# Three causal-mask units written into PSUM by ScalarE, and the weight-square products spread over other gaps of TensorE

## The chip, the core and the metric

The kernel runs on one core of a Trainium2 chip. The metric is the device time of one execution in microseconds (us). The kernel before was run three times: 105.04, 105.14 and 105.75 us, median 105.14 us. One further execution was profiled.

## The reference

Two batches of 256 tokens with 256 features pass through one layer in float32. Each stage adds to x: a causal cross attention with 16 heads of 16 features over the first 256 rows of a context, a causal self attention with one head of width 1024, and a feed-forward network whose weights are rounded to three values and whose activations to 8 bits. Cut to what matters here:

```
sm = einsum('nlhd,nshd->nlhs', q, k) / sqrt(16)      # cross attention, 16 heads
sm = where(triu(ones(L, S), k=1), -inf, sm)          # key after query: masked
p  = softmax(sm);  x = x + (p @ v) @ Wo.T + bo
scores = (xn @ w_q.T) @ (xn @ w_k.T).T / sqrt(1024)  # self attention, xn = layernorm(x)
x = x + softmax(causal(scores)) @ (xn @ w_v.T) @ w_o.T
x = x + bitlinear_ffn(layernorm(x))
```

In the self attention the kernel never forms queries and keys of width 1024. It forms A = w_q^T w_k, a 256 x 256 matrix, once, and likewise one matrix for w_v and w_o.

## The kernel before, in words

Everything is held in SBUF after one load of each input. The five engines run instruction lists that are written out by hand, and each list is executed in its order; semaphores join them. There is no planner.

**Cross attention, first pass (L1).** To subtract each row's maximum before the exponential, the scores are computed once with queries on the partitions. A batch has six *units* (L1_UNITS, L277), each of 128 queries x 1024 scores in two PSUM banks. For each unit TensorE first writes the causal mask into PSUM as a product of an identity with the 128 x 128 tile mask16 (l1_masks, L714 to L725), then adds the score products (l1_scores, L727 to L742); VectorE then takes the maxima of the two banks (maxima, L1185 to L1193) and so frees them. In batch 1 only two pairs of banks are used (l1_slot, L330), so unit u cannot be begun before VectorE has drained unit u-2 (the semaphore l1_drained).

**Second pass (L2).** The scores are computed again with keys on the partitions, the negative maxima being added by a product (l2_shift, L779), and ScalarE takes exponentials straight out of PSUM (exps, L505 to L509). GpSimd zeroes the masked triangle of the result (L408). L2 of a batch has 12 units, taken by ScalarE in order.

**How the two passes are interleaved.** While batch 0 is in its second pass, batch 1 is in its first: l1_l2(u, p) (L811 to L824) writes the masks of unit u of batch 1, waits until ScalarE has freed the banks for pair p of batch 0 (l2_ready, L763), and then issues pair p's shift products and, interleaved, both passes' score products. The program calls l1_l2(2, 0), (3, 1), (4, 2), (5, 3), here called step 0 to step 3, and then l2_quad(0, 2), here called step 4 (L1027 to L1035).

**The weight squares.** A is accumulated in PSUM bank 7 by 16 *pieces* (wqk, L708), each one float32 product of 128 x 128 with 128 x 256 that the trace records as two matmuls. Nothing but the later self attention needs them, so the pieces stand in TensorE's list wherever it might wait: wqk(range(3, 4)) is piece 3. Pieces 3 and 4 stand between the steps above, 5 and 6 around project_v(0), 7 to 10 ahead of l2_quad(1, 2) (L1052), 11 ahead of oproj(0) and 12 to 15 behind it (L1057). The second square, wvo, is arranged in the same way and is not touched.

Behind step 4 TensorE goes on with project_v(0), the products of probabilities and values (pv), the second pass of batch 1, the transposes pv_turn(0), and so on; VectorE computes thresholds, normalise(0) and the ternary weights between.

Of the kernel before, what the change touches and what calls it, by code (L numbers as in the profile page):

```python
# [24 lines left out]
P = 128  # L25
# [12 lines left out]
QT = L // P  # L38
# [13 lines left out]
PAR = ROWS // DH  # L52
HJ = KT * PAR
# [6 lines left out]
ACT = mybir.ActivationFunctionType  # L60
# [3 lines left out]
def perceiver_layer(nc, x, ctx_t, wq_t, wk_t, wv_t, wo_t, bqk, bvo, w_q, w_k, w_v, wo2_t, wg_t, wu_t, wd_t, out):  # L64
    with ExitStack() as ctx:
        def sb(name, shape, dt=F32):
            return ctx.enter_context(nc.sbuf_tensor(name, shape, dt))

        def sem(name):
            return ctx.enter_context(nc.semaphore(name))  # L70
# [45 lines left out]
        ident16 = sb("ident16", [P, P], BF16)  # L116
        ident_h = sb("ident_h", [P, P], F16)
        mask16 = sb("mask16", [P, P], BF16)
        ones32 = sb("ones32", [P, P])
        warm = sb("warm", [P, 1])  # L120
        par_mask = sb("par_mask", [P, PAR])
# [68 lines left out]
        ps = ctx.enter_context(nc.psum_tensor("ps", [P, 8, 512], F32))  # L190

        def bank(i, n=512):
            return ps[:, i, 0:n]
# [5 lines left out]
        def bank16(i, n):  # L199
            return bank(i).bitcast(F16)[:, 0:n]  # L200
# [31 lines left out]
        tern_d = sem("tern_d")  # L232
        tern_round = sem("tern_round")
        l1_done, l1_drained = sem("l1_done"), sem("l1_drained")
        shift_done = sem("shift_done")
        sht_done, sht_evac = sem("sht_done"), sem("sht_evac")
        l2_done = sem("l2_done")
# [39 lines left out]
        L1_UNITS = [(1, 0, 0), (1, 0, 1), (1, 1, 0), (1, 1, 1), (0, None, 0), (0, None, 1)]  # L277
        NL1 = len(L1_UNITS)
# [7 lines left out]
        def l2_probs(b, unit):  # L286
            kt, m, j = unit
            if kt:
                return probs1[b][:, HJ * j:HJ * (j + 1), :]
            return probs0[:, b, HJ * j:HJ * (j + 1), :].rearrange("p (r m) t -> p m r t", m=KT)[:, m]  # L290

        def l2_bank(b, n):
            kt = L2_UNITS[b][n][0]
            return bank(L2_BANK[NL2 * b + n]).rearrange("p (h t) -> p h t", h=HJ if kt else PAR)
# [26 lines left out]
        def shift_psum(b):  # L321

            return bank(3 if b else 4).bitcast(BF16)[:, 0:L]

        def xq_bank(r):


            return bank16(4 * (r // QT) + 2 + r % QT, KT * P)

        def l1_slot(b, u):  # L330
            return 4 * (b == 0 and u in (2, 3)) + 2 * (u % 2)

# [31 lines left out]
        def _(pool):  # L364
# [31 lines left out]
            for b in range(NB):  # L396
                pool.wait_ge(ld[f"x{b}"], 16)
            pool.tensor_copy(ident_h[:], ident32[:]).then_inc(ident_h_done, 1)
            pool.wait_ge(ld["bvo"], 16)
            pool.wait_ge(xn_done, NT)  # L400
            pool.tensor_tensor(xbo[:], x_sb[:], bvo_sb[:, 1, :].unsqueeze(1).to_broadcast([P, NT, D]), ALU.add)\
# [45 lines left out]
        def _(act):  # L447
# [50 lines left out]
            def copy(wait_for, count, dst, src, done):  # L498
                act.wait_ge(wait_for, count)
                act.activation(dst, src, ACT.Copy).then_inc(done, 1)  # L500

            def shift_copy(b):
                copy(sht_done, b + 1, shift_t[:, b, :], shift_psum(b), sht_evac)

            def exps(b, units):  # L505
                for n in units:
                    act.wait_ge(l2_done, NL2 * b + n + 1)
                    act.activation(l2_probs(b, L2_UNITS[b][n]), l2_bank(b, n), ACT.Exp, scale=X_SCALE)\  # L508
                        .then_inc(exp_done, 1)  # L509
# [76 lines left out]
                    .then_inc(tern_d, 1)  # L586

            shift_copy(0)
            exps(0, range(0, 10))
            shift_copy(1)  # L590
            exps(0, range(10, NL2))
            exps(1, range(0, 4))
# [47 lines left out]
        def _(pe):  # L640
# [58 lines left out]
            def square(dst, left, right, pieces, done):  # L699

                for i in pieces:
                    m, k = i // JT, i % JT
                    last = mm(dst[:, m * D:(m + 1) * D], left[:, k, m * P:(m + 1) * P], right[:, k, :],  # L703
                              start=(k == 0), stop=(k == JT - 1))
                    if i == KT * JT - 1:
                        last.then_inc(done, 1)

            def wqk(pieces):  # L708
                square(bank(A_BANK), wsq_sb, wsk_sb, pieces, a_done)
# [4 lines left out]
            def l1_masks(b, u):  # L714

                qt, m, jp = L1_UNITS[u]
                n = NL1 * b + u
                s = l1_slot(b, u)
                if b or u >= 4:
                    pe.wait_ge(l1_drained, n - 1 if b else n - 3)  # L720
                for j in range(2):
                    keys = bank(s + j).rearrange("p (h k) -> p h k", h=PAR if qt else HJ)
                    mm(keys[:, :, qt * P:(qt + 1) * P], ident16[:],  # L723
                       mask16[:].unsqueeze(1).to_broadcast([P, PAR if qt else HJ, P]), start=True, stop=False,
                       skip_group_check=True)  # L725

            def l1_scores(b, u, i):  # L727

                qt, m, jp = L1_UNITS[u]
                j = 2 * jp + i  # L730
                rows = slice(ROWS * j, ROWS * (j + 1))
                dst = bank(l1_slot(b, u) + i)
                if qt:
                    last = mm(dst, q_t[rows, b, m, P:L], kz[rows, m, b, :], start=False, stop=True,  # L734
                              tile_position=(ROWS * j, 0), skip_group_check=True)
                else:
                    for c in range(KT):
                        last = mm(dst[:, c * L:(c + 1) * L], q_t[rows, b, c, 0:P],
                                  kz[rows, c, b, :].rearrange("p (h t) -> p h t", h=PAR)[:, :, 0:P],
                                  start=False, stop=True, tile_position=(ROWS * j, 0), skip_group_check=True)  # L740
                if i:
                    last.then_inc(l1_done, 1)  # L742
# [20 lines left out]
            def l2_ready(b, p):  # L763

                if b == 0 and p == 0:
                    pe.wait_ge(sel_ready, 1)
                    pe.wait_ge(sht_evac, 1)
                elif b == 0 and p < 5:
                    pe.wait_ge(exp_done, 2 * p - 1)
                elif b == 0:  # L770
                    pe.wait_ge(l1_drained, 2 * NL1 - 1)
                elif p == 0:
                    pe.wait_ge(sht_evac, 2)
                    pe.wait_ge(v_evac, 1)
                    pe.wait_ge(exp_done, NL2)
                elif p % 2 == 0:
                    pe.wait_ge(exp_done, NL2 + 2 * p)

            def l2_shift(b, n, i):  # L779

                kt, m, j = L2_UNITS[b][n]
                hh = i if kt else KT * i + m
                rows = slice(ROWS * j, ROWS * j + SHIFT_ROWS)
                mm(l2_bank(b, n)[:, i, :], sel[rows, hh, :], shift_t[rows, b, kt * P:L], start=(i == 0), stop=False,  # L784
                   tile_position=(ROWS * j, 0), skip_group_check=True)

            def l2_scores(b, n, i):

                kt, m, j = L2_UNITS[b][n]
                rows = slice(ROWS * j, ROWS * (j + 1))  # L790
                par, c = divmod(i, KT) if kt else (i, m)
                last = mm(l2_bank(b, n)[:, i, :], kz[rows, c, b, par * L + kt * P:par * L + (kt + 1) * P],  # L792
                          q_t[rows, b, c, kt * P:L], start=False, stop=True, tile_position=(ROWS * j, 0),
                          skip_group_check=True)
                if i == (HJ if kt else PAR) - 1:
                    last.then_inc(l2_done, 1)
# [14 lines left out]
            def l1_l2(u, p):  # L811

                units = (2 * p, 2 * p + 1)
                heads = HJ if L2_UNITS[0][2 * p][0] else PAR
                l1_masks(1, u)
                l2_ready(0, p)
                for i in range(heads):
                    for n in units:
                        l2_shift(0, n, i)
                for half in range(2):  # L820
                    l1_scores(1, u, half)
                    for i in range(half * heads // 2, (half + 1) * heads // 2):
                        for n in units:
                            l2_scores(0, n, i)  # L824
# [202 lines left out]
            shift_turn(0)  # L1027
            wqk(range(2, 3))
            l1_l2(2, 0)
            l1_l2(3, 1)  # L1030
            wqk(range(3, 4))
            l1_l2(4, 2)
            l1_l2(5, 3)
            wqk(range(4, 5))
            l2_quad(0, 2)  # L1035
            wqk(range(5, 6))
            project_v(0)
            shift_turn(1)
            wqk(range(6, 7))
            pv(0, 0)  # L1040
            pv(0, 1)
            l2_quad(1, 0)
# [6 lines left out]
            for half in range(2):  # L1049
                last = mm(bank(WSUM_BANK, 3), ones32[:], wabs[:, half, :], start=(half == 0), stop=(half == 1))  # L1050
            last.then_inc(wsum_done, 1)
            wqk(range(7, 11))  # L1052
            l2_quad(1, 2)
            attn_turn(0)
            wqk(range(11, 12))
            oproj(0)
            wqk(range(12, 16))  # L1057
            pv(1, 0)
            pv(1, 1)
            pe.wait_ge(ld["wsv"], 16)  # L1060
# [417 lines left out]
```

## Time and profile before

| | |
|---|---|
| median of three runs | 105.14 us (105.04 to 105.75) |
| profiled execution | 105.22 us |
| span of its trace | 103.0 us |
| TensorE matmul busy (PE) | 92.5 us, 90% of the span |
| VectorE busy (DVE) | 67.9 us, 66% |
| ScalarE busy (ACT) | 51.3 us, 50% |
| GpSimd busy (POOL) | 31.7 us, 31% |
| share of PE in the chain that ended last | 69%, of DVE 16% |

The span is the stretch that the trace covers; 2.2 us of the profiled execution's 105.22 us lie outside it. A row of the timeline gives the start in us from the span's start, the time from the first start to the last end of the instructions merged into it, the engine, the line of the kernel, and the shapes; in square brackets stands how long the engine was idle before it and what released it. The chain of waits is followed back from the last instruction, so that every microsecond of the span belongs to one row of it. Matmuls are pipelined, and rows of them overlap by some hundredths of a microsecond to a few tenths.

### The profile page before, as it was taken

The page shows a single profiled execution, that of the slowest core. Times are in us where ns is not written, and L with a number is a line of the kernel's source. Part 1 is how long each engine was busy: PE and PEld are TensorE (multiplying, and loading weights), DVE is VectorE, ACT ScalarE, POOL GpSimd, SP SyncE. Part 2 cuts the span into 40 slices and gives each one's busy share as a digit, 9 for nine tenths or more (in the row PEclk, how much of TensorE's full clock was granted, in tenths as well). Part 3 has the DMA queues.
Part 4 walks back from the last instruction along what each step waited for, and adds up shares of the span by engine and source line. Part 5 has one row for each costly group of instructions (what it writes and reads, how often), then busy time and mean ns, then how long its engine had stood idle before and what let it go on. Part 6 is the DMA issues. An engine that isn't in the chain of part 4 may idle for free.

```text
span 103.0 us, 2007 instructions
## 1 busy us (share of the span) xinstructions
PE 92.5 (90%) x776; PEld 65.5 (64%) x776; DVE 67.9 (66%) x148; ACT 51.3 (50%) x102; POOL 31.7 (31%) x67
## 2 busy tenths in 40 slices
PE   1999998997899989999999999999999887799690
PEld 1997625845646757787677688798788531245470
DVE  2229379937999885028986109383057689999971
ACT  1669710320555454561724221997425989566540
POOL 7441317000445331733272000011002638244610
PEclk9999999999999999999999999999999999999999
DMA  1999989999700000000000000000000000000023
GB/s 34 341 373 433 372 316 417 380 379 413 299 16 6 0 0 6 0 0 3 0 6 0 0 0 0 10 0 0 0 0 0 0 3 0 0 0 6 0 74 130
DMA packets 5217, 10.35 MB, mean 100 GB/s; under 512 B 472, under 2 KB 4056, under 8 KB 4696
## 3 DMA queue, kind: packets, MB, share of 16 engines
q1 hardware_dynamic: 4520, 9.57, 24.9%
q10 hardware_dynamic: 688, 0.66, 1.9%
q8 instruction: 6, 0.10, 0.4%
q14 instruction: 3, 0.02, 0.1%
HBM read 9.70 MB, written 0.52 MB: 99 GB/s over the span
## 4 chain that ended last, share of the span: by engine, by line
PE 69%; DVE 16%; issue 6%; ACT 4%; POOL 1%; DVEq 0%; POOLq 0%
PE ps L703 13%; PE ps L792 6%; PE ps L650 6%; PE ps L840 6%; PE ps L875 4%; PE ps L647 4%; PE ps L695 4%; PE ps L662 3%; DVE negmax L1192 3%; PE ps L682 3%; PE ps L893 3%; DVE probs_region L1292 3%; PE ps L734 3%; PE ps L904 3%; PE ps L784 2%
## 5 line engine op out<-in xcount | busy, mean ns | idle before, releaser
L1192 DVE TENSOR_REDUCE negmax<-ps 128x4 f32<-128x1024 f32 (+1 forms) x12 | 14.1, 1217 | 3.7 <-PE ps L734 3.7
L377 POOL TENSOR_TENSOR rstd<-vareps,mhalf 128x2 f32<-128x2 f32 (+1 forms) x7 | 4.6, 663 | 27.8 <-DVE vareps L1146 27.8
L508 ACT ACTIVATE probs_region<-ps 128x512 f32<-128x512 f32 x16 | 8.5, 602 | 4.8 <-PE ps L792 4.8
L408 POOL TENSOR_SCALAR_AFFINE_SELECT probs_region<-probs_region 128x256 f32<-128x256 f32 x16 | 7.4, 470 | 11.2 <-ACT probs_region L508 10.7
L955 PE MATMUL ps<-tern,xq_t 128*128 128x512 bf16 x32 | 8.1, 380 | 2.0 <-ACT probs_region L567 1.1
L703 PE MATMUL ps<-wqk_region 128*128 128x256 f32 x32 | 9.0, 397 | 0.1
L792 PE MATMUL ps<-q_region,k_region 32*128 32x256 f32 (+1 forms) x128 | 8.5, 325 | 0.0
L703 PE MATMUL ps<-wvo_region 128*128 128x256 f32 x32 | 7.9, 386 | 0.0
L955 PEld LDWEIGHTS ps<-tern,xq_t 128*128 128x128 bf16 x32 | 2.4, 97 | 6.5 <-issue 1.9
L792 PEld LDWEIGHTS ps<-q_region,k_region 32*128 32x128 f32 x128 | 6.3, 186 | 0.2
L703 PEld LDWEIGHTS ps<-wvo_region 128*128 128x128 f32 x32 | 5.8, 190 | 1.0 <-issue 0.4
L703 PEld LDWEIGHTS ps<-wqk_region 128*128 128x128 f32 x32 | 5.4, 190 | 1.5 <-issue 0.9
L734 PE MATMUL ps<-k_region,q_region 32*128 32x512 f32 x32 | 6.1, 640 | 0.1
L647 PE MATMUL ps<-ones,ident 128*128 128x128 f32 x18 | 3.8, 399 | 2.3 <-POOL ident L380 2.3
L723 PE MATMUL ps<-mask,ident 128*128 128x256 bf16 (+1 forms) x24 | 5.0, 311 | 0.9 <-DVE negmax L1192 0.9
L567 ACT ACTIVATE probs_region<-ps,gscale 128x512 f32<-128x512 f32 x8 | 5.1, 680 | 1.3 <-PE ps L955 1.3
L1247 DVE SCALAR_TENSOR_TENSOR xn_t_region<-ps,rsum,xn_region 128x256 f32<-128x256 f32 x4 | 1.9, 484 | 5.7 <-PE ps L936 5.6
L408 POOL TENSOR_SCALAR_AFFINE_SELECT k_region<-k_region 128x512 f32<-128x512 f32 x4 | 2.4, 635 | 10.1 <-ACT k_region L508 10.1
L1292 DVE TENSOR_TENSOR probs_region<-ps,probs_region 128x512 f32<-128x512 f32 x8 | 5.4, 682 | 0.0
L840 PE MATMUL ps<-probs_region,v_ext 128*32 128x256 f32 x64 | 5.0, 385 | 0.3 <-DVE v_ext L1182 0.3
L647 PEld LDWEIGHTS ps<-ones,ident 128*128 128x128 f32 x18 | 3.6, 309 | 2.3 <-POOL ident L380 2.3
L440 POOL TENSOR_SCALAR k_region<-probs_region,hqs 128x1024 f32<-128x1024 f32 x3 | 3.4, 1118 | 5.1 <-DVE hqs L1308 5.1
(144 smaller groups left out, 207.4 us busy)
## 6 DMA issues: line engine op xcount, KB each, us to landing
wqk_region<-w_q SPq DMA_DIRECT2D x1, 1024.0 KB, 7.0
wqk_region<-w_k SPq DMA_DIRECT2D x1, 1024.0 KB, 9.0
wg_sb<-wg_t SPq DMA_DIRECT2D x1, 1024.0 KB, 12.3
wu_sb<-wu_t SPq DMA_DIRECT2D x1, 1024.0 KB, 14.2
wd_sb<-wd_t SPq DMA_DIRECT2D x1, 1024.0 KB, 18.3
wvo_region<-w_v SPq DMA_DIRECT2D x1, 1024.0 KB, 11.1
wvo_region<-wo_t SPq DMA_DIRECT2D x1, 1024.0 KB, 12.7
in_region<-x SPq DMA_DIRECT2D x2, 256.0 KB, 4.3
```

The source lines that it names most:

```text
L408: pool.affine_select(out=diag, in_=diag, compare_op=ALU.is_ge, fill=0.0, base=0, pattern=[[0, HJ if unit[0] else PAR], [1, P]], channel_mu ...
L508: act.activation(l2_probs(b, L2_UNITS[b][n]), l2_bank(b, n), ACT.Exp, scale=X_SCALE)\
L567: act.activation(silu[:, r, half * 512:(half + 1) * 512], bank(GATE_BANK[r] + half), ACT.Silu, scale=gscale[:, r:r + 1]).then_inc(silu_don ...
L647: mm(bank(i, P), ident32[:], ones32[:], start=True, stop=True)
L650: return mm(dst, src, ident, start=True, stop=True, is_transpose=True)
L703: last = mm(dst[:, m * D:(m + 1) * D], left[:, k, m * P:(m + 1) * P], right[:, k, :], start=(k == 0), stop=(k == JT - 1))
L734: last = mm(dst, q_t[rows, b, m, P:L], kz[rows, m, b, :], start=False, stop=True, tile_position=(ROWS * j, 0), skip_group_check=True)
L792: last = mm(l2_bank(b, n)[:, i, :], kz[rows, c, b, par * L + kt * P:par * L + (kt + 1) * P], q_t[rows, b, c, kt * P:L], start=False, stop= ...
L840: last = mm(dst[32 * j:32 * j + 32, kt * P:L], v_ext[:, QT * b + kt, h, :], rhs, start=(kt == 0), stop=(kt == QT - 1), tile_position=(0, 3 ...
L955: last = mm(bank(first + j), xq_t[:, r, k, :], wt[:, k, j * 512:(j + 1) * 512], start=(k == 0), stop=(k == KT - 1))
L1192: dve.tensor_reduce(dst, l1_keys(b, u), AX, ALU.max, negate=True).then_inc(l1_drained, 1)
L1292: dve.tensor_tensor(h_sb[:, r, lo:n], bank(GATE_BANK[r] + half), silu[:, r, lo:n], ALU.mult).then_inc(h_done, 1)
```

## The change

GpSimd prepares a tile mask_row of 128 x 2 x 128 in float32, zeros and the mask. For units 3, 4 and 5 of batch 1, ScalarE writes the whole unit (two banks, 128 x 1024) from mask_row into PSUM by one Copy each (l1_seed), as soon as VectorE has drained the two banks; TensorE issues no mask products for these units and waits for ScalarE instead. The three copies stand in ScalarE's list ahead of the exponentials 0, 2 and 4 of batch 0. The pieces of A are handed out anew: two between steps 0 and 1 and between steps 2 and 3, one at each of the other old places there, and two instead of four ahead of l2_quad(1, 2) and behind oproj(0).

```diff
+            pool.memset(mask_row[:, 0, :], 0.0).then_inc(mask_row_done, 1)
+            pool.tensor_copy(mask_row[:, 1, :], mask16[:]).then_inc(mask_row_done, 1)
...
+            def l1_seed(u):
+
+                if seeded(1, u) == 1:
+                    act.wait_ge(mask_row_done, 2)
+                act.wait_ge(l1_drained, NL1 + u - 1)
+                slot = l1_slot(1, u)
+                both = ps[:, slot:slot + 2, :]
+                if L1_UNITS[u][0]:
+                    act.activation(both.rearrange("p j (r t k) -> p (j r) t k", r=PAR, t=QT),
+                                   mask_row[:].unsqueeze(1).to_broadcast([P, 2 * PAR, QT, P]), ACT.Copy).then_inc(l1_seeded, 1)
+                else:
+                    act.activation(both.rearrange("p j (r k) -> p (j r) k", r=HJ),
+                                   mask_row[:, 1, :].unsqueeze(1).to_broadcast([P, 2 * HJ, P]), ACT.Copy).then_inc(l1_seeded, 1)
...
             shift_copy(0)
-            exps(0, range(0, 10))
+            l1_seed(3)
+            exps(0, range(0, 2))
+            l1_seed(4)
+            exps(0, range(2, 4))
+            l1_seed(5)
+            exps(0, range(4, 10))
...
+                if seeded(b, u):
+                    pe.wait_ge(l1_seeded, seeded(b, u))
+                    return
                 if b or u >= 4:
                     pe.wait_ge(l1_drained, n - 1 if b else n - 3)
...
             l1_l2(2, 0)
+            wqk(range(3, 5))
             l1_l2(3, 1)
-            wqk(range(3, 4))
+            wqk(range(5, 6))
             l1_l2(4, 2)
+            wqk(range(6, 8))
             l1_l2(5, 3)
-            wqk(range(4, 5))
+            wqk(range(8, 9))
...
-            wqk(range(7, 11))
+            wqk(range(11, 13))
             l2_quad(1, 2)
             attn_turn(0)
-            wqk(range(11, 12))
+            wqk(range(13, 14))
             oproj(0)
-            wqk(range(12, 16))
+            wqk(range(14, 16))
```

TensorE between the end of step 0 and the start of step 2, before (L723 masks, L784 shift products, L734 first-pass scores, L792 second-pass scores, L703 pieces of A):

```order
L792 MATMUL ps<-q_region,k_region 128x128 x4
L723 MATMUL ps<-mask,ident 128x2x128 x2
L784 MATMUL ps<-shift_t,sel 128x128 x8
L734 MATMUL ps<-k_region,q_region 128x512
L792 MATMUL ps<-q_region,k_region 128x128 x4
L734 MATMUL ps<-k_region,q_region 128x512
L792 MATMUL ps<-q_region,k_region 128x128 x4
L703 MATMUL ps<-wqk_region 128x256
L723 MATMUL ps<-mask,ident 128x512 x2
L784 MATMUL ps<-shift_t,sel 128x256 x4
```

The same stretch in the changed kernel, where the lines are L815, L765, L823 and L731:

```order
L823 MATMUL ps<-q_region,k_region 128x128 x4
L731 MATMUL ps<-wqk_region 128x256 x2
L815 MATMUL ps<-shift_t,sel 128x128 x8
L765 MATMUL ps<-k_region,q_region 128x512
L823 MATMUL ps<-q_region,k_region 128x128 x4
L765 MATMUL ps<-k_region,q_region 128x512
L823 MATMUL ps<-q_region,k_region 128x128 x4
L731 MATMUL ps<-wqk_region 128x256
L815 MATMUL ps<-shift_t,sel 128x256 x4
```

The two mask products ahead of step 1 have become two pieces; those ahead of step 2 are gone and its piece has stayed.

TensorE further on, from the sum of the weights (L1050) to the values of batch 1 (L840), before:

```order
L1050 MATMUL ps<-wabs,ones 128x3 x2
L703 MATMUL ps<-wqk_region 128x256 x4
L784 MATMUL ps<-shift_t,sel 128x256 x8
L792 MATMUL ps<-q_region,k_region 128x256 x8
L650 MATMUL ps<-ident,attn 128x128 x4
L703 MATMUL ps<-wqk_region 128x256
L875 MATMUL ps<-wo_sb,wqk_x_region 128x256 x4
L703 MATMUL ps<-wqk_region 128x256 x4
L840 MATMUL ps<-probs_region,v_ext 32x256 x4
```

and in the changed kernel:

```order
L1083 MATMUL ps<-wabs,ones 128x3 x2
L731 MATMUL ps<-wqk_region 128x256 x2
L815 MATMUL ps<-shift_t,sel 128x256 x8
L823 MATMUL ps<-q_region,k_region 128x256 x8
L678 MATMUL ps<-ident,attn 128x128 x4
L731 MATMUL ps<-wqk_region 128x256
L906 MATMUL ps<-wo_sb,wqk_x_region 128x256 x4
L731 MATMUL ps<-wqk_region 128x256 x2
L871 MATMUL ps<-probs_region,v_ext 32x256 x4
```

Four pieces have left this stretch, two at each of two places.

ScalarE in the changed kernel from the shift of batch 0 on; before, the ten exponentials stood in one row behind the shift (L509 is the shift, L519 and L522 the new copies, L531 the exponentials):

```order
L509 ACTIVATE shift_t<-ps 128x256
L519 ACTIVATE ps<-mask_row 128x1024
L531 ACTIVATE k_region<-ps 128x512 x2
L522 ACTIVATE ps<-mask_row 128x1024
L531 ACTIVATE k_region<-ps 128x512 x2
L522 ACTIVATE ps<-mask_row 128x1024
L531 ACTIVATE probs_region<-ps 128x2x256 x6
L509 ACTIVATE shift_t<-ps 128x256
```

Each copy now stands ahead of a pair of exponentials.

## Rows read from the trace of the kernel before

**Rows 1.** The page, part 2: the granted TensorE clock in 40 equal slices.

```profile
PEclk9999999999999999999999999999999999999999
```

**Rows 2.** Chain of waits, 25 to 31 us: start, us, what.

```profile
25.91 0.59 ACT k_region L508
...
27.88 0.66 PE ps L703 x2
28.54 0.43 PE ps L723 x2
...
30.21 0.58 ACT probs_region L508
```

**Rows 3.** Chain of waits, 44 to 55 us.

```profile
46.06 1.83 PE ps L703 x8
...
52.36 1.73 PE ps L703 x8
```

**Rows 4.** Timeline of TensorE, 25 to 31 us: start, us, what [idle before].

```profile
25.25 0.50 PE L792 MATMUL ps<-q_region,k_region 32*128 32x128 f32 x6
...
26.54 0.23 PE L784 MATMUL ps<-shift_t,sel 12*128 12x128 bf16 x2 [0.44 <-ACT k_region L508]
...
27.39 0.50 PE L792 MATMUL ps<-q_region,k_region 32*128 32x128 f32 x6
27.84 0.70 PE L703 MATMUL ps<-wqk_region 128*128 128x256 f32 x2
...
28.90 0.28 PE L784 MATMUL ps<-shift_t,sel 12*128 12x256 bf16 x2
...
29.78 0.38 PE L792 MATMUL ps<-q_region,k_region 32*128 32x256 f32 x2
...
30.84 0.28 PE L784 MATMUL ps<-shift_t,sel 12*128 12x256 bf16 x2
```

**Rows 5.** Groups by line and shape on ScalarE: count | busy, mean ns | idle before.

```profile
L583 ACT ACTIVATE wd_sb<-wd_sb,wscale 128x1024 f32<-128x1024 f32 x2 | 2.3, 1142 | 0.0
...
L480 ACT ACTIVATE q_region<-ps,bqk_sb 128x256 f32<-128x256 f32 x4 | 1.9, 473 | 2.6 <-PE ps L682 2.6
...
L465 ACT ACTIVATE probs_region<-wqk_x_region 128x128 f32<-128x128 f32 x4 | 1.4, 422 | 1.0 <-DMA wqk_x_region<-wk_t 1.0
...
L525 ACT ACTIVATE y_t<-ps 128x256 f32<-128x256 f32 x2 | 0.8, 383 | 2.2 <-PE ps L893 2.2
...
L545 ACT ACTIVATE probs_t<-ps 128x128 f32<-128x128 f32 x1 | 0.3, 276 | 0.0
```

**Rows 6.** Timelines of VectorE and ScalarE, 23 to 29 us.

```profile
23.94 1.22 DVE L1192 TENSOR_REDUCE negmax<-ps 128x4 f32<-128x1024 f32 x1
25.81 1.22 DVE L1192 TENSOR_REDUCE negmax<-ps 128x4 f32<-128x1024 f32 x1 [0.66 <-PE ps L734]
...
28.08 1.21 DVE L1192 TENSOR_REDUCE negmax<-ps 128x4 f32<-128x1024 f32 x1
...
25.89 1.08 ACT L508 ACTIVATE k_region<-ps 128x512 f32<-128x512 f32 x2 [2.48 <-PE ps L792]
```

**Rows 7.** Timelines of the engines, 44 to 55 us.

```profile
44.72 2.06 ACT L508 ACTIVATE probs_region<-ps 128x512 f32<-128x512 f32 x4 [2.00 <-PE ps L792]
...
48.00 0.42 DVE L1224 TENSOR_TENSOR attn<-ps,rsum 128x256 f32<-128x256 f32 x1
...
49.02 0.66 PE L650 MATMUL ps<-ident,attn 128*128 128x128 f32 x4
...
49.66 2.35 DVE L1374 SCALAR_TENSOR_TENSOR tern<-wg_sb,wnthr,tern 128x2048 bf16<-128x2048 f32 x1
...
50.87 2.49 POOL L408 TENSOR_SCALAR_AFFINE_SELECT probs_region<-probs_region 128x256 f32<-128x256 f32 x4 [3.60 <-ACT probs_region L508]
...
54.02 0.64 PE L840 MATMUL ps<-probs_region,v_ext 128*32 128x256 f32 x8
```

**Rows 8.** Timeline of GpSimd, 10 to 18 us.

```profile
15.06 2.34 POOL L401 TENSOR_TENSOR xbo<-in_region,bvo_sb 128x1024 f32<-128x1024 f32 x1 [3.60 <-DMA bvo_sb<-bvo]
```

More of the change, by code:

```diff
@@ L118, in perceiver_layer @@
         mask16 = sb("mask16", [P, P], BF16)
+        mask_row = sb("mask_row", [P, 2, P])
         ones32 = sb("ones32", [P, P])
@@ L234, in perceiver_layer @@
         l1_done, l1_drained = sem("l1_done"), sem("l1_drained")
+        mask_row_done, l1_seeded = sem("mask_row_done"), sem("l1_seeded")
         shift_done = sem("shift_done")
@@ L328, in xq_bank, with seeded @@
             return bank16(4 * (r // QT) + 2 + r % QT, KT * P)
+        SEEDED = [3, 4, 5]
+        def seeded(b, u):
+            return SEEDED.index(u) + 1 if b and u in SEEDED else 0
         def l1_slot(b, u):
@@ L1029, in _ @@
             l1_l2(2, 0)
+            wqk(range(3, 5))
             l1_l2(3, 1)
-            wqk(range(3, 4))
+            wqk(range(5, 6))
             l1_l2(4, 2)
+            wqk(range(6, 8))
             l1_l2(5, 3)
-            wqk(range(4, 5))
+            wqk(range(8, 9))
             l2_quad(0, 2)
-            wqk(range(5, 6))
+            wqk(range(9, 10))
             project_v(0)
             shift_turn(1)
-            wqk(range(6, 7))
+            wqk(range(10, 11))
             pv(0, 0)
```

## The prediction

> **What bounds the kernel now.** I read the page first, then the chain of waits, then the timelines of the two places that the change touches. The page shows TensorE busy almost throughout, at a granted clock of full speed in all 40 slices [rows 1]; that is the 2.4 GHz level, and nothing here lets the clock fall. So I cost everything at the durations of the trace and ask only where TensorE's list is held up.
>
> In the chain of waits from 25 to 31 us [rows 2] the reader should see two kinds of gap between the steps of the interleaved passes. Ahead of steps 1 and 3 an exponential of 0.58 to 0.59 us stands in the chain: TensorE has finished a step, ScalarE must free the first bank, and the masks that TensorE writes meanwhile are hidden. Ahead of step 2 no exponential stands there but piece 3 (0.66) and the masks of unit 4 (0.43): TensorE itself is late. Later, from 44 to 55 us, the pieces stand in the chain alone [rows 3]: pieces 7 to 10 with 1.83 us and 12 to 15 with 1.73 us. There TensorE waits for nobody, and a piece taken away is time saved.
>
> So the masks are not the gain: two of the three are covered by the wait for ScalarE. The gain would be that gaps which must exist anyway are filled with pieces that cost full price later.
>
> **What is saved later.** Four pieces at 1.73 / 4 = 0.43 us [rows 3]: 4 x 0.43 = **1.73 us**, half at each of two places. Is either covered by something else? At the first, l2_quad(1, 2) needs exponentials that end at 44.72 + 2.06 = 46.78 [rows 7], while the two pieces left end at 46.06 + 1.83 - 0.86 = 47.03 [rows 3], and the next product starts 0.07 before such an end (the chain has masks of unit 4 until 28.97 [rows 2], step 2 starts at 28.90 [rows 4]). 46.96 is past 46.78; the whole 0.86 counts. Next, attn_turn(0) would come 0.86 sooner than 49.02, its second half about 0.22 behind that, at 48.38; but VectorE's normalise(0) hangs on the weight sums, which don't move against it, and ends at 48.00 + 0.42 = 48.42 [rows 7]. With 0.05 for the signal (26.50 to 26.54 in [rows 2, 4]) TensorE is held to 48.47, and I put **0.09 us** back. At the second place pv(1, 0) would move from 54.02 to 54.02 - 1.73 + 0.09 = 52.38, the steps' common delay left out on all sides. It needs GpSimd's first select of the four from 50.87 on; VectorE's L1374, which runs until 49.66 + 2.35 = 52.01 and stays where it is, lies beside them [rows 7]. I take the first select as done in time, with little to spare.
>
> **What the steps cost.** A copy of 1024 columns by ScalarE into PSUM has no row. Nearest is L583, SBUF to SBUF with the same columns, at 1.142 us, but it takes a pointer scale. L480 against L525, 0.473 against 0.383, is the price of a pointer operand: 0.09. So I take **S = 1.05 us** for the new copy. Low end 0.98 (two exponentials of 512 columns start 0.49 apart, [rows 2, 6]); near upper end 1.142; far ends: L465, whose operands are permuted, takes 0.422 where L545 takes 0.276 [rows 5], a factor of 1.53 that would make S 1.61, and on GpSimd a broadcast operation over 1024 columns takes 2.34 [rows 8].
>
> Now step by step; a second ScalarE instruction starts 0.10 before the first one's end (1.08 for two, 0.59 for one).
>
> - Unit 1 is drained at 23.94 + 1.22 = 25.16 [rows 6]. Copy for unit 3: 25.21 to 26.26. The first exponential, which before started at 25.89, now runs 26.16 to 26.75, so step 1 starts at 26.80 instead of 26.54. TensorE meanwhile has two pieces: one alone ends 0.65 after a step's end (27.84 + 0.70 against 27.39 + 0.50 [rows 4]), a second adds 0.43, less the 0.07: 1.01 behind 25.75, at 26.76. Step 1 is 0.26 late.
> - Step 1 lasts 1.35 (26.54 to 27.89) and ends at 28.15. The second exponential ends at 27.24, the copy for unit 4 (drained at 27.03) runs 27.14 to 28.19. The third exponential wants to start 0.14 after the step's end (25.75 to 25.89), at 28.29: the copy has fitted into ScalarE's idle time. It ends at 28.88, step 2 starts at 28.93; before 28.90. TensorE, with piece 5 and no masks, is ready at 28.73. 0.03 late: the masks' 0.43 pay for the earlier slip.
> - Step 2 lasts 1.26 and ends at 30.19. VectorE's maxima of unit 3 begin just behind step 1, 28.19 to 29.40; copy for unit 5, 29.45 to 30.50; fifth exponential 30.40 to 30.99. TensorE needs 30.19 + 1.01 = 31.20 for pieces 6 and 7 and is the later one. Step 3 starts at 31.20 instead of 30.84: **0.36 us late**.
> - Step 4 has the same fill and the same wait as before and inherits 0.36. VectorE's later maxima move by 0.11 to 0.14 and the products of project_v(0) by 0.36, so that wait stays covered.
>
> The two GpSimd operations for mask_row fall into its 3.60 us of idleness before 15.06 [rows 8], ten microseconds ahead of their first use. Without that cover they would delay the first copy by their length, under 1 us.
>
> **Sum.** -1.73 + 0.36 + 0.09 = -1.28 us. The profiled execution took 105.22 us, 0.08 above the median of the runs; 105.22 - 1.28 = 103.94, or 103.86 from the median. I predict **103.9 us**. With S at 0.98 step 3 still waits for TensorE, at 31.16, and the sum is -1.32; at 1.142 step 3 starts at 31.29 and it is -1.19.
>
> The Trainium skill (ScalarE: Activation LUTs, Step-by-step: what each stage is for) holds that ScalarE reaches PSUM with less latency than SBUF. No row here has ScalarE write PSUM; by that rule S lies under 1.05, and since TensorE sets step 3 anyway, the sum would only move to about -1.32.
>
> **The rivals.**
>
> 1. *The later places refill* (0.17). The gap at pv(1, 0) is taken over by the selects: ScalarE's exponentials come sooner, but GpSimd lies beside VectorE's L1374, and four selects take 2.49 us there, ending at 53.36 [rows 7]. If pv(1, 0) waits for them, the second 0.86 is lost: -0.42, 104.8 us. For it: a margin that I can't read below 0.1. Against: pv(1, 0) needs the first select only.
> 2. *ScalarE's copies are dear* (0.15). With S = 1.61 ScalarE is never idle from 25.21 on, and step 3 starts at three copies plus five exponentials, 27.51 + 3S = 32.34: 1.50 late, -0.14, 105.1 us. For it: source with a repeated row, destination in PSUM, neither timed here. Against: the innermost runs are 128 contiguous columns, unlike L465.
> 3. *Slower: the copies become the bound* (0.08). The same sum passes zero when step 3 is 1.64 late, from S = 1.66 us on. At the 2.34 of the broadcast row it starts at 34.53, 3.69 late: +2.05, 107.3 us. For it: the exponentials stand behind the copies in one list, so every excess is paid three times. Against: another engine's row; ScalarE's own row of 1024 columns is under half of it.
>
> That the change does something else than it says is excluded by the order of instructions: the four pieces are gone where the diff says.
>
> **How the numbers follow.** My forecast has 0.58, with its own range of 103.6 to 104.3. About 1% is what a measurement of this kernel can tell from no change: faster means under 104.1, slower over 106.2. Most of my forecast (0.51) lies under 104.1; its upper part and rivals 1 and 2 within 1%; rival 3 above. That gives 0.52, 0.40 and 0.08. The range 103.5 to 104.9 holds the forecast and rival 1 and leaves out rival 3, most of rival 2 and a little below.
>
> **What would show it.** In the profile after: copies of 1.0 to 1.1 us on ScalarE; step 1 about 0.26 late, step 2 on time, step 3 about 0.36 late, with TensorE and not ScalarE last there; l2_quad(1, 2) about 0.5 earlier than before and pv(1, 0) about 1.3. Wrong would be a copy over 1.3 us, a chain that runs through ScalarE from step 1 to step 4, or a wait for GpSimd at pv(1, 0).

## The result, and the profile after

The changed kernel takes 104.94 us (median of 20 runs, 104.32 to 105.72) beside 105.5 us of the kernel before (20 runs, 105.04 to 106.6). The ratio is **0.9935, 95% interval 0.9909 to 0.9961**: faster, by 0.7 us (the two medians by themselves differ by 0.56), which is about half of the 1.28 us forecast and less than the 1% that the prediction took as the least that a measurement can tell from no change. The span of its trace is 102.5 us, before it was 103.0.

Spans of single traces need one correction. The first shift product of batch 0, which lies ahead of everything that the change moves on TensorE and ScalarE, starts at 24.41 us in the trace before and at 24.61 in the one after, and between 24.42 and 25.73 in the ten experiments below: the warm-up products and the first loads differ from one execution to the next (the warm-up products take 3.99 us after, L675, and 3.80 before, where they are L647). All shifts below are counted from that product on; "net" means that. After is 0.75 us shorter net.

The page after, parts 1 and 2: busy time and granted clock.

```profile
PE 91.9 (90%) x770; PEld 65.3 (64%) x770; DVE 68.1 (66%) x148; ACT 54.2 (53%) x105; POOL 32.8 (32%) x69
...
PEclk9999999999999999999999999999999999999999
```

ScalarE works 2.9 us more than before, which is the three copies; the clock stays at its upper level (2.4 GHz), as in [rows 1]. Timeline of ScalarE after, 25 to 33 us (start, us, what [idle before]):

```profile
25.45 1.03 ACT L519 ACTIVATE ps<-mask_row 128x1024 f32<-128x1024 f32 x1 [1.84 <-DVE negmax L1225]
26.41 1.07 ACT L531 ACTIVATE k_region<-ps 128x512 f32<-128x512 f32 x2
27.36 1.03 ACT L522 ACTIVATE ps<-mask_row 128x1024 f32<-128x1024 f32 x1
28.61 1.08 ACT L531 ACTIVATE k_region<-ps 128x512 f32<-128x512 f32 x2 [0.22 <-PE ps L823]
29.80 1.03 ACT L522 ACTIVATE ps<-mask_row 128x1024 f32<-128x1024 f32 x1
```

A copy takes 1.03 us, where 1.05 was taken. The Trainium skill (ScalarE: Activation LUTs, Step-by-step: what each stage is for) calls PSUM the lower-latency target for ScalarE; 1.03 lies on that side of 1.05, but no run here times the same copy into SBUF, so none shows it. Where the copies stand, there were idle stretches before [rows 6]. Now the chain of waits after, 25 to 33 us (start, us, what), for the same stretch as [rows 2]:

```profile
25.95 1.08 PE ps L731 x4
27.03 0.10 issue
27.14 0.23 PE ps L815 x2
...
28.63 0.59 ACT k_region L531
29.22 0.14 issue
29.36 0.28 PE ps L815 x2
...
30.61 1.06 PE ps L731 x4
31.67 0.21 PE ps L815 x2
```

Step 3 follows two pieces without any wait: TensorE is last there, as forecast. But steps 1 and 2 (27.14, 29.36) stand behind 0.10 and 0.14 us of "issue", time in which nothing that the profile shows was awaited; before, the step followed the exponential's end at 26.50 by 0.04 [rows 2, 4]. What sits there is in the trace at the line of the wait for the exponential (count, duration in ns min/median/max, first and last start):

```profile
L800 PEldq EVENT_SEMAPHORE  x3: 51/51/51, 27.0 to 31.4; - x3
```

The wait has become an instruction of its own on TensorE's sequencer, instead of riding on the product, that is, being waited for by the product itself. The Trainium skill (Perfetto Trace Analysis, Identifying Dependency Chains) says that an instruction that waits for several engines may get such semaphore instructions ahead of it, and this trace agrees, with 51 ns each. Net, steps 1 to 4 are late by 0.40, 0.26, 0.57 and 0.57; forecast were 0.26, 0.03, 0.36 and 0.36.

The late places, chain after from 46 to 55 us, for the stretch of [rows 3]:

```profile
46.82 0.97 PE ps L731 x4
47.79 0.33 PE ps L815 x8
48.12 0.87 PE ps L823 x16
48.99 0.71 PE ps L678 x4
...
52.36 0.86 PE ps L731 x4
53.23 1.44 PE ps L871 x32
```

Two pieces instead of four stand at each place; the turns of batch 0 take 0.71 in the chain, 0.60 before; pv(1, 0) starts right behind the pieces. It waits for GpSimd's first select, and that was close. Timeline after, the four selects and the first weights of pv(1, 0):

```profile
50.87 3.25 POOL L417 TENSOR_SCALAR_AFFINE_SELECT probs_region<-probs_region 128x256 f32<-128x256 f32 x4 [2.85 <-ACT probs_region L531]
53.16 0.16 PEld L871 LDWEIGHTS ps<-probs_region,v_ext 128*32 128x32 f32 x8 [0.33 <-POOL probs_region L417]
```

The idle 0.33 us ahead of these weights stood there before too, where the select was long done (L840 at 54.01), so the select costs nothing here. But the first of the four now takes 2.17 us, where it took 1.41 before, and ends at 53.04, 0.12 ahead of the weights. So far the net gain is 1.06 us (pv(1, 0) starts at 53.16 and not 54.02, 0.20 of start added). It doesn't last. The chain after from 61 to 66 us:

```profile
61.26 1.74 PE ps L924 x8
63.01 0.02 issue
63.03 0.02 ACTq L547
63.05 0.35 issue
63.40 0.09 ACT y_t L548
63.49 0.41 issue
63.89 0.60 ACT wqk_x_region L509
64.50 0.04 issue
64.54 1.99 PE ps L906 x8
```

and the same stretch of the kernel before:

```profile
62.12 1.73 PE ps L893 x8
63.85 0.44 PE ps L650 x4
64.29 0.87 PE ps L703 x4
65.15 1.93 PE ps L875 x8
```

In the chain before, the output projection of batch 1 (L875) follows TensorE's own work. After, ScalarE's wait for y of batch 0 (L547) is over at 63.05, but the copy of y (L548) starts 0.35 later; the next copy, of attn, is late with it, and the projection (L906) now hangs on ScalarE. That costs 0.31 us (1.06 net gain down to 0.75). There was no slack to take it up: in the kernel before, the copy of attn ends at 65.03 and the projection's first weights load at 65.08, and after, they follow at the same distance (64.49 and 64.54). Nothing in the prediction speaks of that place.

### The profile page after: what moved, and what is told of

Read it like the earlier page. It is cut to its first block, busy times and chain, and to the rows that moved or that the text cites. A ratio compares the mean times of both kernels' runs of the same rounds, so it can differ in the third digit from the quotient of the medians.

```text
span 102.5 us, 2004 instructions
## 1 busy us (share of the span) xinstructions
PE 91.9 (90%) x770; PEld 65.3 (64%) x770; DVE 68.1 (66%) x148; ACT 54.2 (53%) x105; POOL 32.8 (32%) x69
## 4 chain that ended last, share of the span: by engine, by line
PE 68%; DVE 17%; issue 7%; ACT 4%; POOL 1%; DVEq 0%; POOLq 0%; ACTq 0%
PE ps L731 12%; PE ps L823 6%; PE ps L871 6%; PE ps L678 5%; PE ps L906 4%; PE ps L675 4%; PE ps L723 4%; PE ps L690 4%; DVE negmax L1225 4%; PE ps L924 3%; PE ps L710 3%; DVE probs_region L1325 3%; PE ps L765 3%; PE ps L935 3%; PE ps L815 2%
## 5 line engine op out<-in xcount | busy, mean ns | idle before, releaser
L417 POOL TENSOR_SCALAR_AFFINE_SELECT probs_region<-probs_region 128x256 f32<-128x256 f32 x16 | 8.2, 519 | 10.6 <-ACT probs_region L531 10.1
L531 ACT ACTIVATE probs_region<-ps 128x512 f32<-128x512 f32 x16 | 8.4, 600 | 3.9 <-PE ps L823 3.9
L731 PE MATMUL ps<-wqk_region 128*128 128x256 f32 x32 | 9.5, 404 | 0.1
L823 PE MATMUL ps<-q_region,k_region 32*128 32x256 f32 (+1 forms) x128 | 8.5, 325 | 0.0
L731 PE MATMUL ps<-wvo_region 128*128 128x256 f32 x32 | 7.9, 386 | 0.0
L823 PEld LDWEIGHTS ps<-q_region,k_region 32*128 32x128 f32 x128 | 6.4, 186 | 0.2
L731 PEld LDWEIGHTS ps<-wqk_region 128*128 128x128 f32 x32 | 5.3, 189 | 1.9 <-issue 1.3
L731 PEld LDWEIGHTS ps<-wvo_region 128*128 128x128 f32 x32 | 5.8, 190 | 1.0 <-issue 0.4
L765 PE MATMUL ps<-k_region,q_region 32*128 32x512 f32 x32 | 6.1, 639 | 0.1
L675 PE MATMUL ps<-ones,ident 128*128 128x128 f32 x18 | 4.0, 414 | 2.3 <-POOL ident L387 2.3
L675 PEld LDWEIGHTS ps<-ones,ident 128*128 128x128 f32 x18 | 3.8, 323 | 2.3 <-POOL ident L387 2.3
L1329 DVE TENSOR_REDUCE habs<-probs_region 128x1 f32<-128x1024 f32 x4 | 4.9, 1220 | 0.0
```

Of the source, the lines that this page charges most:

```text
L417: pool.affine_select(out=diag, in_=diag, compare_op=ALU.is_ge, fill=0.0, base=0, pattern=[[0, HJ if unit[0] else PAR], [1, P]], channel_mu ...
L675: mm(bank(i, P), ident32[:], ones32[:], start=True, stop=True)
```

## The experiments

Theory A puts the half of the gain that is missing down to two things: 0.09 us for each late wait that is written second, and a stall of ScalarE (the 0.35 us ahead of the copy of y) that depends on where an instruction stands in its list. The rivals: the masks in PSUM disturb their neighbours; the stall belongs to the copy of y, or to chance.

The table collects the traces (us): lateness of steps 1 to 4, the gap ahead of the copy of y of batch 0, and the end of the span, net against before; beside them the measured ratio. Each run has one trace; most of the intervals are as wide as the effects, so where a row below is told from another by 0.1 to 0.4 us, it is by the trace.

| run | steps 1 to 4 | gap | end, net | ratio, 95% interval |
|---|---|---|---|---|
| before | 0 | 0.04 | 0 | 1 |
| after | 0.40 0.26 0.57 0.57 | 0.35 | -0.75 | 0.9935 (0.9909 to 0.9961) |
| e1_swap | 0.31 0.08 0.39 0.39 | 0.37 | -0.90 | 0.9922 (0.9885 to 0.9958) |
| e2_pad | 0.40 0.26 0.57 0.57 | 0.04 | -1.04 | 0.9883 (0.9833 to 0.9934) |
| e3_both | 0.25 0.02 0.33 0.33 | 0.04 | -1.26 | 0.9877 (0.9824 to 0.9931) |
| e9_both_pad1 | 0.25 0.02 0.33 0.33 | 0.04 | -1.27 | 0.9835 (0.9792 to 0.9878) |
| e4_before_pad | 0 0 0 0 | 0.37 | +0.34 | 1.0032 (0.9995 to 1.0068) |
| e8_before_pad3 | 0 0 0 0 | 0.05 | +0.01 | 1.0003 (0.9964 to 1.0041) |
| e5_before_wait | 0.09 0.09 0.18 0.22 | 0.05 | +0.21 | 1.0011 (0.9972 to 1.0049) |
| e6_pieces_only | 0.45 0.45 1.19 1.19 | 0.04 | -0.44 | 0.9949 (0.9911 to 0.9988) |
| e7_seeds_only | 0.40 0.26 0.45 0.44 | 0.37 | +0.75 | 1.0023 (0.9981 to 1.0064) |
| e10_seeds_pad | 0.40 0.26 0.44 0.44 | 0.05 | +0.44 | 1.0040 (0.9993 to 1.0087) |

**The order of two waits (e1_swap).** In l1_masks and l1_l2:

```diff
                 if seeded(b, u):
-                    pe.wait_ge(l1_seeded, seeded(b, u))
                     return
...
                 l2_ready(0, p)
+                if seeded(1, u):
+                    pe.wait_ge(l1_seeded, seeded(1, u))
```

> The changed kernel with the two waits ahead of the shift product in the other order on TensorE: first the exponential (exp_done), then the seed (l1_seeded). Nothing else differs. Theory A (the late wait is paid as an instruction of TensorE's sequencer, because only the first of two waits rides on the product): the separate instruction is now the wait for the seed, which is long satisfied, and the wait for the exponential rides on the product again. From the end of the exponential to the start of the shift product at steps 1 and 2 it is 0.06 us and not 0.144, the two steps are 0.18 us less late together, and the time is 0.18 us below the changed kernel's (ratio to before about 0.992). Rival B (the seed that ScalarE writes into PSUM holds up the shift product or its neighbours through the memory): the latency stays at 0.14 whichever wait is written first, and the time stays at the changed kernel's. The stall of 0.36 us ahead of the copy of y of batch 0 stays under both.

The chain at step 2:

```profile
29.10 0.59 ACT k_region L531
29.69 0.05 issue
29.73 0.28 PE ps L814 x2
```

0.05 us in place of 0.14, and steps 3 and 4 come 0.18 sooner: theory A's number, with the masks still written by ScalarE. The rival of a disturbance by those masks falls. The end of the trace agrees (0.15 net); the measured ratio by itself couldn't tell it.

**The same in the kernel before (e5_before_wait).** In l2_ready:

```diff
                 elif b == 0 and p < 5:
+                    pe.wait_ge(consts, 4)
                     pe.wait_ge(exp_done, 2 * p - 1)
```

> The kernel before with one wait more on TensorE ahead of the shift products of batch 0's first steps: a semaphore that has stood at its value since the start, written ahead of the wait for the exponential. No mask, copy or piece is moved. Theory A (of two waits ahead of a product only the first rides on it, and the second, here the late one, is an instruction of TensorE's sequencer): from the end of the exponential to the start of the shift product it is 0.14 us and not 0.055 wherever the exponential is what ended last, which is at three steps of batch 0, so 0.27 us slower than before (ratio 1.0025). Rival B (the 0.14 us come of the masks that ScalarE writes into PSUM): nothing moves, ratio 1.000.

The row of the wait, and the chain at step 1:

```profile
L770 PEldq EVENT_SEMAPHORE  x3: 51/51/51, 27.0 to 31.4; - x3
```

```profile
26.36 0.59 ACT k_region L508
26.94 0.14 issue
27.08 0.23 PE ps L785 x2
```

A wait that had been satisfied for over 20 us makes the late one dear: +0.09 at steps 1 and 3, +0.04 at step 4, nothing at step 2, where TensorE is last anyway. That is 0.22, against 0.27 expected (step 4 was partly covered). The measured ratio is too wide to tell 0.2 us from nothing; the trace carries this one.

**ScalarE's place in its list (e2_pad).**

```diff
+        pad = sb("pad", [P, 8])
...
             fetch(ACT.Exp)
+            for i in range(2):
+                act.activation(pad[:, i:i + 1], ones32[:, 0:1], ACT.Copy)
```

> The changed kernel with two idle activations of 128 x 1 added on ScalarE at the very start, behind the first table's load, where ScalarE waits for weights anyway; they write a tile that nothing reads. Theory A (the 0.36 us between the end of the wait for y of batch 0 and the start of its copy are a fetch of ScalarE's next block of instructions, whose edge the three added copies have moved to this place): two instructions more move the edge two instructions up, to where ScalarE waits for TensorE anyway; the gap is 0.04 to 0.05 us, the copy of attn of batch 1 and the output projection of batch 1 start 0.3 us earlier, and the time is 0.3 us below the changed kernel's (ratio to before about 0.991). Rival (the stall belongs to the work at that place: the bank read while TensorE writes beside it, or chance): the gap stays at 0.3 to 0.4 us, and the time at the changed kernel's. Rival 2 (the gap goes, but a later stage refills: the chain behind the output projection is set by something else): the gap goes and the time does not move.

The gap falls from 0.35 to 0.04 and the end comes 0.29 us sooner: two idle instructions at the start (activations of one column, into a tile that nothing reads) make the kernel faster. The measured ratio goes the same way, 0.9883 beside 0.9935, but the intervals overlap. The place, the bank and the work there are unchanged, so the stall doesn't belong to them.

**The stall in the kernel before (e4_before_pad, e8_before_pad3).** The same lines in the kernel before, with range(4) and range(3).

> The kernel before with four idle activations of 128 x 1 added on ScalarE at the very start, and nothing of the change. The changed kernel has four recorded instructions more on ScalarE ahead of the copy of y of batch 0 (three copies and one wait). Theory A (an edge between blocks of ScalarE's instructions): the stall of some 0.3 us now stands in the kernel before at the copy of y of batch 0, the output projection of batch 1 is 0.3 us later, and the time is 0.3 us above before (ratio 1.003). Rival (the stall comes of the change's copies into PSUM, or of chance): no gap over 0.05 us there, ratio 1.000.

> The kernel before with three idle activations on ScalarE at the start, one fewer than in the run before. Theory A (an edge between blocks of ScalarE's instructions, which stood between the wait for y of batch 0 and its copy with four): with three the edge stands one instruction later, behind the copy of y, so the copy starts 0.04 us after its wait and the stall shows ahead of the next instruction, the copy of attn of batch 1, which then starts up to 0.8 us after the copy of y and not 0.49; the output projection waits for that copy, so the time is 0 to 0.3 us above before. Rival (any idle activation at the start delays the copy of y by 0.3 us): the gap of 0.37 us stays at the copy of y.

With four, the chain of the kernel before shows the stall of the kernel after:

```profile
64.73 0.02 ACTq L527
64.75 0.37 issue
65.12 0.07 ACT y_t L528
65.20 0.42 issue
65.62 0.60 ACT wqk_x_region L503
```

With three, ScalarE's timeline has none:

```profile
65.00 0.60 ACT L528 ACTIVATE y_t<-ps 128x512 f32<-128x512 f32 x1 [2.50 <-PE ps L896]
65.49 0.59 ACT L503 ACTIVATE wqk_x_region<-ps 128x512 f32<-128x512 f32 x1
```

+0.34 with four, +0.01 with three: an edge, not a price per instruction. Nothing of the change is in either kernel. That the stall would show behind the copy of y with three did not come: the next copy starts 0.49 later as ever. If there is a stall at that place, it is hidden while ScalarE is busy; no row shows it. The measured ratio of e4, 1.0032, has an interval that reaches just below 1.

**Both mended (e3_both, e9_both_pad1).** The changed kernel with the order of waits of e1_swap, the two waits ahead of ScalarE's first copy exchanged as well, and two or one idle activations:

```diff
+                act.wait_ge(l1_drained, NL1 + u - 1)
                 if seeded(1, u) == 1:
                     act.wait_ge(mask_row_done, 2)
-                act.wait_ge(l1_drained, NL1 + u - 1)
```

> Both at once on the changed kernel: the waits for the exponential first on TensorE, the wait for the drain first on ScalarE's first copy, and two idle activations at ScalarE's start. Theory A: 0.18 us from the two steps, 0.04 us from the first copy and 0.3 us from the stall, about 0.5 us below the changed kernel, near 104.4 beside a kernel before of 105.5 (ratio about 0.989 to 0.990), which is the forecast's gain of 1.28 us but for the size of the steps. Rival B (memory contention at the steps) leaves the steps and gains at most 0.3 us; the rival that the stall belongs to the place gains at most 0.2 us.

> The kernel with both orders of waits swapped and the idle activations at ScalarE's start, but with one of them instead of two. Theory A: with one the edge between the blocks of ScalarE's instructions stands just ahead of the wait for y of batch 0, where ScalarE idles for over 2 us, so the gap ahead of the copy of y stays at 0.04 us and the time is that of the kernel with two, 1.2 to 1.3 us below before (ratio about 0.988). Rival (the stall goes with the number of idle activations as such, some of it per activation): half of the stall comes back, 0.15 us, ratio about 0.990.

The stretch around the output projection of batch 1 in the chain of e3_both is again TensorE alone (the last row is cut off by the window):

```profile
61.83 1.73 PE ps L928 x8
63.55 0.44 PE ps L681 x4
63.99 0.86 PE ps L734 x4
64.86 1.28 PE ps L910 x5
```

Net -1.26 and -1.27 us. The steps are late by 0.25, 0.02, 0.33 and 0.33, where the prediction had 0.26, 0.03, 0.36 and 0.36. One activation does as much as two. The medians are 104.46 and 104.18 us, of six runs each. Both beat the kernel before, and the interval of e9_both_pad1 lies below that of the changed kernel. Its ratio makes more of the gain than its trace does: beside 104.18 the kernel before had 106.23 us in the same round.

**Each part alone (e6_pieces_only, e7_seeds_only, e10_seeds_pad).** e6 leaves the masks to TensorE and moves the pieces; e7 moves the masks and leaves the pieces where they were; e10 is e7 with two idle activations.

```diff
-        SEEDED = [3, 4, 5]
+        SEEDED = []
```

```diff
-            wqk(range(11, 13))
+            wqk(range(7, 11))
...
-            wqk(range(14, 16))
+            wqk(range(12, 16))
```

(the first is e6, which also leaves out the three calls of l1_seed; the second shows the late places of e7)

> The changed kernel's moved weight-square pieces alone: eight pieces stand early, in the gaps of batch 0's steps and behind, and eight less at the two late places; the masks of the three units stay products of TensorE, and ScalarE has no copies of them. By the rows of the kernel before, a mask's products and a piece together no longer fit into the gap: steps late by about 1.2 us, 1.73 us given back at the two late places, 0.11 us lost at the turns, so 0.4 us below the kernel before (ratio 0.996); no stall at the copy of y under theory A, since ScalarE has no more instructions than before. The rival, that the pieces find room in the gaps beside the masks anyway and the copies are a loss only, gives 1.6 us below before (ratio 0.985).

> The changed kernel's masks alone: the three units' masks are written by ScalarE, the weight-square pieces stand where the kernel before has them. Theory A: the steps are late by about 0.45 us (copies of 1.03 us in the chain of the exponentials, 0.09 us of each doubled wait), nothing is given back at the late places, and the stall of 0.3 us stands at the copy of y, since ScalarE has the same four instructions more: 0.7 to 0.8 us above the kernel before (ratio 1.007). The rival, that freeing TensorE of the masks is what the gain came from, gives a time below before.

> The kernel with the masks alone written by ScalarE, pieces at their old places, and two idle activations at ScalarE's start. Theory A: the stall of 0.32 us of the run without them goes and the steps' lateness stays, so 0.44 us above before (ratio 1.004) by the trace, beside 0.76 us of the same kernel without them. Rival (the masks on ScalarE cost nothing, and the median of the run without them, 0.2 % above before, tells it better than its trace): ratio 1.000 or below.

In e6 two pieces and the masks stand one behind the other in the chain and step 3 is 1.19 late:

```profile
31.73 1.06 PE ps L728 x4
32.79 0.43 PE ps L751 x2
33.23 0.21 PE ps L812 x2
```

Net -0.44 in the trace, 0.54 by the ratio. The masks on ScalarE alone are a loss by the trace: +0.75 net with the stall, +0.44 without. The measured ratio of e7, 1.0023, says less than that, and its interval just leaves out the 1.007 expected; that of e10, 1.0040, is what its trace says, with an interval that just takes in 1. So by the traces the pieces without the masks gain 0.4, the masks without the pieces lose 0.4, and the two together, mended, gain 1.27: the masks on ScalarE are worth what they leave free in the gaps, 0.86 us less lateness at step 3 (1.19 against 0.33).

## Why the prediction came out at half the gain

- **Where the time is to be saved: right.** The pieces removed gave 1.73 us (chain rows of 0.97 and 0.86 instead of 1.83 and 1.73 [rows 3]), and the turns took 0.11 back, where 0.09 was put down.
- **S, the copy: right**, 1.03 for 1.05. Rivals 2 and 3, which need an S of about 1.6 or more, fall with it.
- **Rival 1, a wait for the selects at pv(1, 0): didn't come.** pv(1, 0) follows the pieces directly, although the select group there ran until 50.87 + 3.25 = 54.12; the first select was enough. It was enough by 0.12 us, so the forecast's "little to spare" held, but only just: with one more piece taken away there (0.43) pv(1, 0) would have waited for the select.
- **The signal of 0.05 from the exponential to the next step: the first step that failed.** The working had "26.75, so step 1 starts at 26.80". The change put a second wait ahead of the same product; the late one then takes 0.14 from the exponential's end to the product, and ScalarE's first copy pays in the same way (0.09 from the drain's end to the copy, where 0.05 was taken; 0.03 in e3_both and e9_both_pad1, where that order is exchanged too). Steps 3 and 4 are 0.57 late instead of 0.36: **0.21 us**. The prediction counted what the added wait waits for, and not that it is one more wait on an instruction which already has one. With both orders exchanged the forecast's step times come out to 0.03.
- **Behind pv(1, 0) everything moves with TensorE: the second, and larger, step that failed**. The sum has no term for anything behind pv(1, 0); it puts it at nothing without a reason. The runs showed **0.31 us** there: with four more recorded instructions on ScalarE (three copies and a wait) a stall stands ahead of the copy of y, on a path without slack. Whether the kernel before has that stall at another place, out of sight, no row shows.
- **Sum.** -1.28 + 0.21 + 0.02 + 0.31 = -0.74 against -0.75 net and -0.7 measured. The two misses have one sign, which neither the range of S nor any rival covered: all the ways to lose that were written down hang on S or on the late places. The time of 104.94 lies just above the range's upper end of 104.9; part of that is the starting point, since the kernel before, 105.14 in the three runs of the prediction, was at 105.5 in these 20.

## What to carry to other kernels

Ahead of an instruction that sets the pace, count the waits: write the one that comes last first, so that it rides on the instruction, and the early ones behind it. After any change of an engine's list, look in the chain for "issue" rows behind a wait that is already over; if adding an idle instruction far ahead makes one vanish, it was the place in the list and not the work, and it can be moved to where the engine idles anyway. Freeing a gap on one engine can be worth nothing alone: here it lost 0.4 us until the work from elsewhere was put into the gap.

## What the runs showed of the hardware that was not expected

- A second wait ahead of a product costs 0.09 us if it is the late one and nothing that the traces show if it is the early one (0.14 against 0.05 from the exponential's end to the shift product; a semaphore instruction of 51 ns stands in between). On ScalarE's first copy it costs 0.06 (0.09 in e1_swap against 0.03 in e3_both).
- ScalarE stalls once by 0.32 us between two neighbouring places of its list (gap 0.35 to 0.37 instead of 0.04 to 0.05): seen with 0 idle activations in the changed kernel and with 4 in the kernel before, gone with 3 there, and gone with 1 and 2 in the changed kernel. In the four runs that have it, the copy of y is the 64th row that the trace records of ScalarE, its waits included; in the others it is the 60th, 63rd, 65th or 66th. The page lists two queues of instruction transfers, q8 with six in every run and, with three:

```profile
q14 instruction: 3, 0.02, 0.1%
```

  In the trace these three move 8192 bytes each. In the four runs with the stall the second one starts 0.64 to 0.75 us after the copy of y; with three idle activations in the kernel before 1.00 us after it, with none 1.44; and in the four kernels with the copies and idle activations none starts near it, but one starts 21 to 23 us ahead of it. A transfer thus goes with the place in the list, which speaks for an edge between blocks of instructions. But in the runs with the stall it starts only when the stall is over, so it is not itself what ScalarE waits for, and why one instruction more moves it by over 20 us no row shows. What ScalarE waits for in the 0.32 us stays open.
- The Trainium skill (Runtime: NRT & Kernel Launch, Instruction fetch mechanics) says that an engine streams its instructions in blocks and that crossing from one to the next is mostly hidden. If the stall is such a crossing, which is argued here and not shown, then the kernel before and e8_before_pad3 agree, with 0.04 and 0.05 us ahead of the copy of y, and the changed kernel shows a crossing that is not hidden, behind a wait on the critical path, at 0.31 us of the end.
